# Rows of a kernel matrix turned by DMA transposes in place of fp32 transposes on TensorE

**Profiler page.** How to read it: one execution, slowest core, us unless ns; L and a number is a source line. 1 busy time by engine, 2 the same in 40 slices (tenths; PEclk the granted TensorE clock), 3 DMA queues, 4 the chain that set the end, 5 groups by cost and what they waited for, 6 DMA issues and landing times.

```text
span 198.7 us, 2839 instructions; the slowest of 8 cores (196.1 to 198.7 us)
## 1 busy us (share of the span) xinstructions
PE 182.5 (92%) x1078; PEld 101.1 (51%) x1078; DVE 148.1 (75%) x270; ACT 62.4 (31%) x103; POOL 95.1 (48%) x115
## 2 busy tenths in 40 slices
PE   5399969998999999999999999989999999998990
PEld 4134414443444489745664665545565663543570
DVE  0360789789792218998899779899979899988343
ACT  0200562772552214023205224233323233343320
POOL 1000695093000000035399756277876989698721
PEclk9999999999999999999999999999999999999999
DMA  4979939930000000000000000003920001010141
GB/s 109 235 290 220 308 105 369 327 153 0 2 0 3 0 0 3 3 0 2 0 0 3 0 0 0 3 2 56 254 111 3 0 0 53 20 66 22 58 153 53
DMA packets 5852, 14.85 MB, mean 75 GB/s; under 512 B 720, under 2 KB 976, under 8 KB 5712
## 3 DMA queue, kind: packets, MB, share of 16 engines
q1 hardware_dynamic: 4976, 12.59, 20.5%
q10 hardware_dynamic: 864, 2.10, 3.7%
HBM read 12.58 MB, written 2.10 MB: 74 GB/s over the span
## 4 chain that ended last, share of the span: by engine, by line
PE 64%; DVE 25%; DMA 4%; ACT 4%; issue 2%; POOLq 0%; DVEq 0%; POOL 0%
PE banks L439 20%; PE banks L401 17%; PE banks L515 16%; PE banks L539 6%; DMA xT<-xT 4%; DVE wpart L795 3%; DVE a_row L1014 2%; PE banks L497 2%; DVE xs L850 2%; ACT xs L648 1%; DVE zl L842 1%; DVE sq L930 1%; DVE xpart L795 1%; DVE wvo L834 1%; ACT wg L653 1%
## 5 line engine op out<-in xcount | busy, mean ns | idle before, releaser
L439 PE MATMUL banks<-zg 128*128 128x128 f16 (+3 forms) x216 | 25.0, 272 | 0.0
L439 PE MATMUL banks<-zl 128*128 128x128 f16 (+3 forms) x216 | 24.9, 272 | 0.0
L515 PE MATMUL banks<-vo,wg 128*128 128x512 f16 (+1 forms) x120 | 21.9, 336 | 1.0 <-issue 1.0
L401 PE MATMUL banks<-wvo,xs 128*128 128x512 f16 x96 | 22.5, 379 | 0.1
L515 PE MATMUL banks<-vo,wl 128*128 128x512 f16 x96 | 22.0, 379 | 0.0
L401 PE MATMUL banks<-xs,wg 128*128 128x512 f16 x96 | 21.0, 379 | 0.0
L539 PE MATMUL banks<-xT,low_l 128*128 128x512 f32 x32 | 17.3, 697 | 4.0 <-DMA xT<-xT 4.0
L439 PEld LDWEIGHTS banks<-zl 128*128 128x128 f16 x216 | 16.3, 98 | 8.1
L439 PEld LDWEIGHTS banks<-zg 128*128 128x128 f16 x216 | 16.4, 100 | 7.2
L1222 POOL TENSOR_TENSOR norm<-sq,half 128x8 f32<-128x8 f32 x1 | 1.7, 1667 | 38.1 <-DVE sq L930 38.1
L1165 POOL TENSOR_TENSOR rmask<-mask,rn_b 128x896 f32<-128x896 f32 (+6 forms) x7 | 9.7, 1379 | 14.7 <-DVE low_l L991 9.9
(11 more groups left out here) (150 smaller groups left out, 327.9 us busy)
## 6 DMA issues: line engine op xcount, KB each, us to landing
mask<-adj SPq DMA_DIRECT2D x1, 4096.0 KB, 25.4
xs<-x SPq DMA_DIRECT2D x1, 2048.0 KB, 11.3
y<-xs SPq DMA_DIRECT2D x7, 256.0 KB, 2.0
xT<-xT ACTq DMA_DIRECT2D x4, 256.0 KB, 9.2
low_l<-WlT SPq DMA_DIRECT2D x4, 256.0 KB, 8.4
xT<-xT ACTq DMA_DIRECT2D x2, 512.0 KB, 10.2
low_l<-Wg_blocks SPq DMA_DIRECT2D x2, 512.0 KB, 5.2
low_l<-Wv SPq DMA_DIRECT2D x2, 512.0 KB, 8.4
```

Source lines behind the costliest of these rows:

```text
L401: last = nc.tensor.matmul(out, left(a, c), right(b, c), start=(n == 0), stop=(n == len(passes) - 1))
L439: last = nc.tensor.matmul(gram[k][:, place], z[k][:, l, c, tokens], z[k][:, r, c, others], start=(c == 0 and n == 0), stop=(c == DC - 1 an ...
L515: last = nc.tensor.matmul(out, left[:, a, j, :], vo[:, b, j, cols], start=(n == 0), stop=(n == len(passes) - 1))
```

**Old kernel.**

- time, median of 3: 199.88 us (199.76 to 200.57)
- the profiled execution: its own time / span of the slowest core: 200.4 us / 198.7 us
- spans of all cores: 196.1 to 198.7 us
- PE busy: 182.5 us (92%)
- DVE busy: 148.1 us (75%)
- POOL busy: 95.1 us (48%)
- ACT busy: 62.4 us (31%)
- mean DMA rate: 75 GB/s

**Task.**

```python
# x (8,1024,512), adj (1024,1024) 0/1, weights (512,512), fp32; per batch entry:
z_l, z_g, v = h @ W_lang.T, h @ W_grav.T, h @ W_V.T
zn  = z_l / max(norm(z_l), EPS)
A_l = max(zn @ zn.T, 0) * not_eye
A_g = exp(-max(sq_i + sq_j - 2 * z_g @ z_g.T, 0) / (2 sigma^2)) * not_eye
K_k = (A_k * adj) / max(rowsum(A_k * adj), EPS)          # k = l, g
K   = w_l * K_l + (1 - w_l) * K_g                        # w_l = sigmoid(gate_logit)
y   = layernorm(h + (K @ v) @ W_O.T)
```

**Change tried.** Row i of K is no longer transposed on TensorE. ScalarE rounds the whole row right of the diagonal to fp16 in a new buffer `k_row`, VectorE subtracts to get its low part there, and the SyncE queue turns each part into `kt` with one DMA transpose. The rounding of row i + 1 waits for the transpose of the same part of row i, which reads that buffer. The output product waits for the two transposes in place of the copies out of PSUM. The degrees move to bank 6, which the turns leave, and the spread coefficients have bank 7; VectorE reads the L coefficients from that bank, and only the G half is copied to SBUF, for GpSimd. TensorE writes the next coefficients once that copy and VectorE's scaling are done. Gram rows 4, 5 and 6 change banks, so that row 4 does not share one with row 3. The load of x's rows is issued on the ScalarE queue, and the stores of y are interleaved with the transposes on SyncE's. The diff, without the declarations of signals:

```diff
     GRAM_BANKS = (2, 0)
-    turn_jobs = [(i, j, min(j + BANK // P, NT)) for i in range(LAST) for j in range(i + 1, NT, BANK // P)]
-    turns_of = [[n for n, job in enumerate(turn_jobs) if job[0] == i] for i in range(NT)]
-    def late_turns(i):
-        return turns_of[i - 1][1:] if i > 0 else []
-    def turns_to(i):
-        return sum(len(turns) for turns in turns_of[:i + 1])
     V_FIRST = 3
-    v_before_turn = [(3,), (5,)] + [()] * (NT - 2)
-    v_around_turn = [(4,), (6,), (7,)] + [()] * (NT - 3)
+    v_before = [(3,), (5,)] + [()] * (NT - 2)
+    v_around = [(4,), (6,), (7,)] + [()] * (NT - 3)
     KT_SLOTS = 4
...
         row_ps = [banks[:, 6, :], banks[:, 7, :]]
-        turn_ps = banks[:, 6, :]
-        deg_ps = banks[:, 7, 0:2]
-        dinv_ps = banks[:, 7, 2:4]
-        spread_ps = banks[:, 7, 2 * P:4 * P]
+        deg_ps = banks[:, 6, 0:2]
+        dinv_ps = banks[:, 6, 2:4]
+        spread_ps = banks[:, 7, 0:2 * P]
         mask = sb("mask", [P, NT * NT, P])
...
         e_row = sb("e_row", [P, 2, N - P])
-        coef_b = sb("coef_b", [P, 2, 2, P])
+        coef_b = sb("coef_b", [P, 2, P])
+        k_row = sb("k_row", [P, 2, N - P], F16)
         wpart = sb("wpart", [P, 3, DC])
...
                 return slice((i + 1) * P, N)
-            start = (i + 1) % 2 * BANK
+            start = i % 2 * BANK
             return slice(start, start + (LAST - i) * P)
...
             sp.dma_start(mask[:], adj).then_inc(mask_loaded, DMA)
-            sp.wait_ge(proj_ready, SETUP + NT)
-            sp.dma_start(rows, x.rearrange("(t p) d -> p t d", p=P)).then_inc(rows_loaded, DMA)
-            for i in range(LAST):
+            def turn(i, part):
+                sp.wait_ge((k_hi_ready, k_lo_ready)[part], i + 1)
+                if i >= KT_SLOTS:
+                    sp.wait_ge(out_ready, i - KT_SLOTS + 1)
+                sp.dma_start_transpose(kt_part(i, part, slice(i + 1, NT)),
+                                       k_row[:, part, 0:(LAST - i) * P]).then_inc(turned[part][i], DMA)
+            def store(i):
                 sp.wait_ge(y_ready, i + 1)
                 sp.dma_start(y_rows[i], rows[:, i, :]).then_inc(y_stored, DMA)
+            for i in range(NT):
+                if i < LAST:
+                    turn(i, HI)
+                    turn(i, LO)
+                for r in normalise_in_row[i]:
+                    store(r)
+            for r in rest(normalise_in_row)[:-1]:
+                store(r)
             for n, cols in enumerate(halves_of_d):
...
                         pe.wait_ge(acc_ready[k], i)
-                    pe.wait_ge(coef_b_ready, i)
+                    pe.wait_ge(coef_ready, i)
                 for k in (L, G):
...
             def spread_coef(i):
                 pe.wait_ge(coef_ready, i + 1)
+                if i > 0:
+                    pe.wait_ge(coef_b_ready, i)
+                    pe.wait_ge(low_l_scaled, i)
                 for k in (L, G):
...
                 last.then_inc(coef_spread, 1)
-            def turn(n):
-                i, start, end = turn_jobs[n]
-                pe.wait_ge(k_formed, i + 1)
-                if n > 0:
-                    pe.wait_ge(turn_drained, n)
-                else:
-                    pe.wait_ge(spread_read, 2 * HALVES)
-                for j in range(start, end):
-                    last = nc.tensor.transpose(turn_ps[:, (j - start) * P:(j - start + 1) * P],
-                                               a_row[:, i % 2, (j - i - 1) * P:(j - i) * P], ident[:])
-                last.then_inc(turn_ready, 1)
             def out_product(i, out, cols, between=None):
...
                     if n == 0:
-                        pe.wait_ge(turn_hi, turns_to(i))
+                        if i < LAST:
+                            pe.wait_ge(turned[HI][i], DMA)
                         pe.wait_ge(low_hi, i + 1)
                     if n == 2 * NT:
-                        pe.wait_ge(turn_drained, turns_to(i))
+                        if i < LAST:
+                            pe.wait_ge(turned[LO][i], DMA)
                         pe.wait_ge(low_lo, i + 1)
...
             for i in range(NT):
-                def turning(n, passes):
+                def spreading(n, passes):
                     if n == passes // 2:
                         spread_coef(i)
-                    if n == 3 * passes // 4:
-                        for first in turns_of[i][:1]:
-                            turn(first)
                 if i < LAST:
                     gram_row(i, L)
-                for n in late_turns(i):
-                    turn(n)
                 degrees(i)
...
                     gram_row(i + 1, G)
-                for t in v_before_turn[i]:
+                for t in v_before[i]:
                     v_job(t)
-                for t in v_around_turn[i]:
-                    v_job(t, between=turning)
+                for t in v_around[i]:
+                    v_job(t, between=spreading)
                 for r in out_in_row[i]:
-                    out_row(r, between=turning)
+                    out_row(r, between=spreading)
             for r in rest(out_in_row):
...
                     act.wait_ge(low_added, i - 1)
-                nc.scalar.copy(coef_b[:, i % 2].rearrange("p k q -> p (k q)"), spread_ps).then_inc(coef_b_ready, 1)
+                nc.scalar.copy(coef_b[:, i % 2, :], spread_ps[:, G * P:(G + 1) * P]).then_inc(coef_b_ready, 1)
             def slot_free(i):
...
                     act.wait_ge(out_ready, i - KT_SLOTS + 1)
-            def turned(n):
-                i, start, end = turn_jobs[n]
-                slot_free(i)
-                act.wait_ge(turn_ready, n + 1)
-                nc.scalar.copy(kt_part(i, HI, slice(start, end)),
-                               tiles(turn_ps[:, 0:(end - start) * P])).then_inc(turn_hi, 1)
+            def row_hi(i):
+                act.wait_ge(k_formed, i + 1)
+                if i > 0:
+                    act.wait_ge(turned[HI][i - 1], DMA)
+                part = slice(0, (LAST - i) * P)
+                nc.scalar.copy(k_row[:, HI, part], a_row[:, i % 2, part]).then_inc(k_hi_ready, 1)
             def low_column(i):
...
             for i in range(NT):
-                for n in late_turns(i):
-                    turned(n)
                 if i < LAST:
...
                     exponent(i + 1)
-                for t in v_before_turn[i]:
+                if i < LAST:
+                    row_hi(i)
+                for t in v_before[i]:
                     v_hi(t)
                 copy_coef(i)
-                for n in turns_of[i][:1]:
-                    turned(n)
-                for t in v_around_turn[i]:
+                for t in v_around[i]:
                     v_hi(t)
+                    if t == LAST:
+                        nc.scalar.dma_start(rows, x.rearrange("(t p) d -> p t d", p=P)).then_inc(rows_loaded, DMA)
                 if i > 0:
...
                                                e_row[:, i % 2, part], ALU.mult, ALU.add).then_inc(k_formed, 1)
-            def turned(n):
-                i, start, end = turn_jobs[n]
-                dve.wait_ge(turn_hi, n + 1)
-                nc.vector.tensor_tensor(kt_part(i, LO, slice(start, end)), tiles(turn_ps[:, 0:(end - start) * P]),
-                                        kt_part(i, HI, slice(start, end)), ALU.subtract).then_inc(turn_drained, 1)
+            def row_lo(i):
+                dve.wait_ge(k_hi_ready, i + 1)
+                if i > 0:
+                    dve.wait_ge(turned[LO][i - 1], DMA)
+                part = slice(0, (LAST - i) * P)
+                nc.vector.tensor_tensor(k_row[:, LO, part], a_row[:, i % 2, part], k_row[:, HI, part],
+                                        ALU.subtract).then_inc(k_lo_ready, 1)
             def scale_low(i):
...
                 for t, run in low_columns(L, i):
-                    factor = coef_b[:, i % 2, L, :].unsqueeze(1).broadcast_to([P, t.stop - t.start, P])
+                    factor = spread_ps[:, L * P:(L + 1) * P].unsqueeze(1).broadcast_to([P, t.stop - t.start, P])
                     last = nc.vector.tensor_tensor(run, run, factor, ALU.mult)
...
                 coefficients(i)
-                for n in late_turns(i):
-                    turned(n)
                 for r in residual_in_row[i][:1]:
...
                     add_low(i - 1)
-                for t in v_before_turn[i]:
+                for t in v_before[i]:
                     v_lo(t)
-                for n in turns_of[i][:1]:
-                    turned(n)
+                if i < LAST:
+                    row_lo(i)
                 scale_low(i)
-                for t in v_around_turn[i]:
+                for t in v_around[i]:
                     v_lo(t)
...
                 for t, run in low_columns(G, i):
-                    factor = coef_b[:, i % 2, G, :].unsqueeze(1).broadcast_to([P, t.stop - t.start, P])
```

(7 more changed lines are left out.)

**Effect.** Faster: a run takes 1.4% less time than it did.

| | before | after |
|---|---|---|
| median of 4 runs | 199.91 us (199.76 to 200.57) | 197.29 us (196.61 to 198.06) |
| ratio after / before, 95% interval | | 0.9864 [0.9816, 0.9911] |
| span of the profiled core | 198.7 us | 194.9 us |
| degrees of row 0 to the start of output row 7 | 82.65 us | 79.40 us |

The spans of the cores differ by 2 us because of the setup. The change took 3.25 us from it.

A forecast was written before the change was run, and what follows sets the result against it. TensorE was taken to bound rows 0 to 6 of K, VectorE and GpSimd the work after about 148 us. 199.9 us less 3.2 us (2.4 + 0.76) gave 196.7, taken as 197.0 us for new waits; range 195.2 to 202.0.

The forecast's parts named there:

- TensorE sets the pace through rows 0 to 6 of K: From 97 us on TensorE is almost never idle, so it bounds rows 0 to 6, with VectorE following closely.
- the 0.11 us a tile: Cost of one fp32 transpose on TensorE's chain: four cost 0.44 us, the 28 removed 3.1 us in all.
- VectorE start each row's mask when the Gram row arrives: VectorE follows TensorE closely; at 147.66 us it waited 1.10 us for TensorE before a row's mask.
- The shift: 2.4 us for 22 tiles and 0.76 us for a wait, reached at the mask of row 4: Gain counted up to 147.66 us: 22 transposes off TensorE, 2.4 us, plus one wait, 0.76 us, together 3.2 us.
- the point where VectorE and GpSimd take over: After about 148 us VectorE and GpSimd bound the work; output row 7 cannot start before their last coefficients.
- The wait for a formed row (0.76 us) goes with the transposes: Two TensorE waits for a formed row of K vanish, 0.76 and 0.77 us; only the 0.76 is counted.
- VectorE's two changes cancel: On VectorE, the low part moving from PSUM to SBUF sources and the scaling reading one PSUM operand were let cancel.
- The DMA transposes are hidden: K's row is used three rows later, so even 6 us a transpose, 12 us for both parts, is hidden.
- The slow way, 10 us a part: DMA transposes at 20 us a row delay the next row's rounding 6 us: about 203 us; slower by over 0.5%, chance 0.22.
- Some of the shift is lost in new waits (0.3 us): The sum of 196.7 us was raised to 197.0 us, as some of the shift should go into new waits.

**Why the prediction was right in its sum, and where its steps were not.**

The forecast was 197.0 us for the change, and 197.29 us was measured. The stage from row 0's degrees to the start of output row 7, the same on all eight cores to 0.06 us, fell from 82.65 to 79.40 us. The main cause of the gain is that TensorE no longer does the transposes. With them taken out of the kernel before, K right of the diagonal left out of the product, Gram rows 4 to 6 in the changed kernel's banks, and VectorE and ScalarE copying as before, it took 197.65 us and 80.08 us in that stage: 0.9862 [0.9828, 0.9895] of the time before, where the whole change has 0.9864 [0.9816, 0.9911].

Not all of that is the transposes' own time. Up to the degrees of row 3 the changed kernel gains 2.95 us. Of these, 1.97 us are TensorE's time for 18 transposes: they came back when idle transposes were put in. The other 0.98 us went with one slow instruction of VectorE, the forming of row 2, that TensorE had waited for. It was fast in both kernels without the transposes, but with idle ones too: it hung on which of two instructions started 0.06 us earlier, on all eight cores alike, and nothing in the prediction foresaw that the change would turn the order: that part is luck. At the end of the stage, then, TensorE's own time is worth about 1.5 us of the 3.25: 2.57 less 0.98 us when the transposes are taken out, and 1.46 us when idle ones are put back (the first is an estimate, as the 0.98 us were read at row 3). About 1 us is the slow instruction, and the rest is VectorE's.

**TensorE sets the pace through rows 0 to 6 of K: true up to row 3.** Up to the degrees of row 3, 34 of the stage's 79 us, TensorE is not idle in the changed kernel. With 27 idle transposes of the identity put back on TensorE, the 18 of them up to there cost 1.97 us, the 0.11 us a tile that the prediction took from the chain of waits. After row 3 the nine others cost nothing. The chain of waits after, from 97 us on (start, us, what):

```profile
125.66 0.34 PE banks L482 x4
126.00 2.63 PE banks L444 x12
128.65 0.75 DVE e_row L966
129.40 0.80 DVE a_row L1010
...
145.28 0.68 DVE low_l L1029
145.96 0.47 DVE a_row L984 x2
...
164.09 0.17 DVE coef L1004
...
164.31 0.43 PE banks L493 x2
```

From 128.65 to 164.31 us TensorE isn't on it at all. Before, but for row 2's forming, the chain ran through TensorE's matmuls to 156 us:

```profile
155.02 1.32 PE banks L439 x12
...
156.37 0.43 DVE a_row L988 x2
```

The change moved the limit to VectorE. How close it was could be seen before: the prediction had VectorE start each row's mask when the Gram row arrives, but row 3's mask waited for nothing, as VectorE was late there after the slow forming of row 2:

```profile
137.87 0.68 DVE L988 SCALAR_TENSOR_TENSOR a_row<-banks,rmask 128x512 f32<-128x512 f32 x1
```

**The shift: 2.4 us for 22 tiles and 0.76 us for a wait, reached at the mask of row 4.** The sum, 3.2 us, came out at output row 7 (3.25 us in that stage), but not where the prediction put it. At the mask of row 4, which the prediction took for the point where VectorE and GpSimd take over, VectorE had gained only 1.21 us; TensorE had gained 2.95 us at row 3's degrees. The other 2 us were gained on VectorE in rows 4 to 7, for which the prediction had counted nothing: the scalings of those rows took 4.3 us in place of 7.1, the forming of K 1.5 in place of 2.3, the additions 8.8 in place of 9.6, while the low part took 3.9 in place of 1.3. That 3.2 us was met this closely is luck: two of its terms were off, and the gain in rows 4 to 7 made up for them.

**The wait for a formed row (0.76 us) goes with the transposes: it went, but not because the wait was taken out.** With TensorE waiting for each formed row again, beside the idle transposes, the stage was 80.84 us against 80.86 without that wait. It existed because GpSimd had started an addition on SBUF 0.06 us ahead of VectorE's forming of row 2, which then took 2.16 us; in every other kernel here VectorE came first and took 0.87 to 0.99 us. The four transposes behind the wait took 0.22 us longer too, so the term was 0.98 us and not 0.76. In this trace, once VectorE has such an instruction second, it stands until GpSimd's is over (131.25 + 1.54 = 132.79 us, and 0.68 us later it ends).

This is what the Trainium skill, page "SBUF — State Buffer", section "Who interferes with whom", states: a VectorE instruction with two SBUF inputs contends with a GpSimd instruction that reads SBUF, and which of them blocks is decided by the order of issue. The traces agree: 2.16 and 0.88 us for the same 640 columns.

**VectorE's two changes cancel: the mis-sized step.** They don't in VectorE's time: the low part from SBUF costs 5.1 us more (10.3 against 5.2), the scaling with the coefficients in PSUM saves 3.7 us (6.2 against 9.9). Both show in the kernel's time. With the L coefficients copied to SBUF by ScalarE and read there by VectorE, the changed kernel took 202.55 us, slower than before by 1.2% (1.0116 [1.0085, 1.0148]). With the low part formed for the first 128 columns only it took 195.47 us. So the change pays for the transposes on VectorE, and it is a gain only with VectorE reading the L coefficients from PSUM. SBUF coefficients made the stage 5.88 us longer and VectorE's scalings 5.7 us; ScalarE's second copy delayed GpSimd by 0.62 us at the most. How the loss divides between VectorE's time and the order in which it and GpSimd then meet was not tried.

**The DMA transposes are hidden: right, by a small margin at row 2.** They landed in 2.2 to 3.1 us, in 7.6 and 6.5 us for the two of row 2, which met the 2 MB load of x's rows. The slow way, 10 us a part, did not come; its time, about 203 us, lay above the stated range of 195.2 to 202.0. In the changed kernel no engine is shown waiting for a transpose; the second one of row 2 landed at 142.2 us, 1.4 us before VectorE began the next low part. With idle transposes on TensorE, VectorE once waited 0.64 us and ScalarE 0.6 us for those of row 2.

**Some of the shift is lost in new waits (0.3 us): not seen.** A new wait is there, 1.36 us for row 6's coefficients, but the stage gained 3.25 us, the whole sum and not less. The time fell by 2.6 us, and its interval, 1.8 to 3.7 us, can't tell the two apart.

**What to carry to other kernels.**

When work is taken off the engine that leads, look at how close the next one follows: here 18 tiles of TensorE's work were worth the 2 us that they took until VectorE led, and nine further tiles nothing. Look also at what a wait is made of: 1 us of the gain hung on which of two engines started an instruction 0.06 us earlier. Work moved from a PSUM operand to SBUF operands on VectorE isn't priced by its columns when GpSimd is busy on SBUF: price it by the GpSimd instruction it may stand behind, and keep one operand of the instructions around it in PSUM where a bank is free.

**What the runs showed of the hardware.**

A subtraction of 128 columns with both operands in SBUF took 1.07 us on average beside a busy GpSimd, and 0.28 us where GpSimd was done at once. A scaling of 512 columns took 0.68 us with one operand in PSUM and 1.40 us with both in SBUF, at the same place in the kernel.

A DMA transpose from SBUF to SBUF of 32 to 229 KB landed in 2.2 to 3.1 us, and SyncE's queue took 1.1 to 2.0 us over each issue; beside a 2 MB load it took 6.5 to 7.6 us.

A drop of TensorE's clock can cost nothing. With SBUF coefficients and the short low part, the clock of seven of the eight cores fell after TensorE had been idle for about 2.2 us. On the slowest of them (columns: stretch, its length, busy us of the engines, granted clock, DMA share, GB/s):

```profile
165.00:170.00 5.00, 3.93 (x12) 1.67 (x13) 4.83 (x13) 2.15 (x7) 3.21 (x7) 0.67 0.17 59
```

Twelve matmuls took 4.44 us in place of 2.75, part of the stretch being at 1.2 in place of 2.4 GHz. On the eighth core the clock held, row 7's degrees came 1.69 us sooner, and output row 7 began at the same time (83.72 and 83.73 us after row 0's degrees), since it waits for VectorE and GpSimd. With SBUF coefficients and the whole low part TensorE was idle for 2.33 us at the same place, and the clock stayed at full speed on all eight cores.
